# A token tower with attention and routed experts: spread slots in the attention, four row buffers and Silu in the experts

### Which function is being tuned?

```python
def encoder(x, ...):                      # six layers: attention, layernorm, relu ffn, layernorm
    ...
def _L0_attn_ref(x, Wq, bq, Wk, bk, Wv, bv, Wo, bo):
    q = (x @ Wq + bq).reshape(B, S, nh, hd)
    k = (x @ Wk + bk).reshape(B, S, nh, hd)
    v = (x @ Wv + bv).reshape(B, S, nh, hd)
    scores = jnp.einsum('bqhd,bkhd->bhqk', q, k) / jnp.sqrt(jnp.asarray(hd, x.dtype))
    scores = jnp.where(band[None, None, :, :], scores, -jnp.inf)
    attn = jax.nn.softmax(scores, axis=-1)
    out = jnp.einsum('bhqk,bkhd->bqhd', attn, v).reshape(B, S, Hs)
    return out @ Wo + bo

def _L0_ffn_ref(hidden_states, w_gate, w1_e, w3_e, w2_e, w1_s, w3_s, w2_s):
    weights, idx = _gate(x, w_gate)       # grouped top-k: 4 of 16 experts per token
    combine = (jax.nn.one_hot(idx, E, dtype=x.dtype) * weights[..., None]).sum(1)
    g = jax.nn.silu(jnp.einsum('th,efh->tef', x, w1_e))
    u = jnp.einsum('th,efh->tef', x, w3_e)
    routed = jnp.einsum('tef,ehf,te->th', g * u, w2_e, combine)
    shared = _swiglu(x, w1_s, w3_s, w2_s)
    return (routed + shared).reshape(shape)

h = encoder(x)
h = h + attention(_layernorm(h))
h = h + experts(_layernorm(h))
```

### What does the change do?

In the attention, the norm of a sequence's four tiles (`x_shift` on VectorE, `x_norm` on ScalarE) goes from slot r = -5 to one tile in each of the slots -8 to -5, behind the rest of ScalarE's slot; the projections go to one or two per slot: query 0 | key 0, query 1 | key 1 in slots -3 to -1, and values 0 to 3 in slots 0 to 3. In the experts, tanh on ScalarE and two operations of VectorE become Silu on ScalarE and one product on VectorE; rows get four buffers, which take the place of two tiles of the attention, and the first four row loads go ahead of the late weights; the loads of the sums go from SyncE's queue (one a step, steps 12 to 19) to ScalarE's (one in four steps, steps 10 to 38).

```diff
             def x_norm(w, i):
-                act_e.wait_ge(nb_ready, w)
+                act_e.wait_ge(nb_ready, 4 * w - 4 + i + 1)
                 ...
                 for w, r in active(slot):
-                    if w > 0 and r == -5:
-                        for i in range(TT):
-                            x_norm(w, i)
                     if r == -4:
                         xT_high(w, 0)
                         xT_high(w, 1)
                     if r == -3:
                         query(w, 0)
+                    if r == -2:
                         key(w, 0)
-                    if r == -2:
-                        values(w, 0)
                         query(w, 1)
                     if r == -1:
                         key(w, 1)
-                        values(w, 1)
-                    if r in (1, 3):
-                        values(w, (r + 3) // 2)
+                    if r in range(TT):
+                        values(w, r)
                     ...
+                for w, r in active(slot):
+                    if w > 0 and r + 8 in range(TT):
+                        x_norm(w, r + 8)
...
-            def x_shift(w):
-                dve.wait_ge(rs_ready, 4 * w)
+            def x_shift(w, i):
+                dve.wait_ge(rs_ready, 4 * w - 4 + i + 1)
                 dve.wait_ge(x_ready, 4 * w)
-                dve.scalar_tensor_tensor(out=nb[:, :], in0=mv[:, :, 0], scalar=-1.0, in1=rs[:, :], op0=ALU.mult,
-                                         op1=ALU.mult).then_inc(nb_ready, 1)
+                dve.scalar_tensor_tensor(out=nb[:, i:i + 1], in0=mv[:, i, 0:1], scalar=-1.0, in1=rs[:, i:i + 1],
+                                         op0=ALU.mult, op1=ALU.mult).then_inc(nb_ready, 1)
...
# TensorE: project() and values() go to the same slots, with waits to match
...
-        xb = [sb(f"xb{i}", [P, 2, D]) for i in range(3)]
+        xb = [buf[:, i:i + 2, :] for buf in (both.y, both.x) for i in (0, 2)]
...
             def load_rows(n):
-                wait(sp, xT_ps, n - 2)
+                wait(sp, xT_ps, n - 3)
                 ...
-                sp.dma_start(xb[n % 3][:, :, :], src).then_inc(x_in[n % 3], 16)
+                sp.dma_start(xb[n % 4], src).then_inc(x_in[n % 4], 16)
...
-            load_rows(0)
+            for n in range(4):
+                load_rows(n)
             for e in range(LATE, EXPERTS):
                 load_expert(sp, ins, SHARED + e, late_raw[:, e - LATE, :], late_in)
-            load_rows(1)
-            load_rows(2)
             ...
             for q in range(STEPS + 2):
-                if q + 3 < ROW_SETS:
-                    load_rows(q + 3)
+                if q + 4 < ROW_SETS:
+                    load_rows(q + 4)
                 if 0 <= q - 2 < PAIRS:
                     store_z(q - 2)
-                if q - 12 in range(BATCH):
-                    load_sums(q - 12)
...
             def tanh(q):
                 act_e.wait_ge(h_ps, q + 1)
                 wait(act_e, act_ready, q - 1)
-                act_e.activation(th[q % 2][:, :, :], ps_h[q % 2][:, :, 0, :], ACT.Tanh, scale=0.5).then_inc(tanh_ready, 1)
+                act_e.activation(th[q % 2][:, :, :], ps_h[q % 2][:, :, 0, :], ACT.Silu).then_inc(tanh_ready, 1)
...
+            def load_sums(w):
+                if w == 0:
+                    act_e.wait_ge(late_ready, 1)
+                    act_e.wait_ge(sh_lo_ready, 1)
+                act_e.dma_start(acc[:, TT * w:TT * w + TT, :], h_dram[w, :, :, :]).then_inc(acc_in, 16)
...
+                if q - 10 in range(0, 4 * BATCH, 4):
+                    load_sums((q - 10) // 4)
                 if 0 <= q < STEPS:
                     tanh(q)
...
             def silu_times_up(q):
                 dve.wait_ge(tanh_ready, q + 1)
-                dve.scalar_tensor_tensor(out=th[q % 2][:, :, :], in0=th[q % 2][:, :, :], scalar=1.0,
-                                         in1=ps_h[q % 2][:, :, 0, :], op0=ALU.add, op1=ALU.mult).then_inc(silu_ready, 1)
-                dve.wait_ge(silu_ready, q + 1)
                 wait(dve, aT_ps, q - 1)
-                dve.scalar_tensor_tensor(out=act_f[q % 2][:, :, :], in0=th[q % 2][:, :, :], scalar=0.5,
-                                         in1=ps_h[q % 2][:, :, 1, :], op0=ALU.mult, op1=ALU.mult).then_inc(act_ready, 1)
+                dve.tensor_tensor(act_f[q % 2][:, :, :], th[q % 2][:, :, :], ps_h[q % 2][:, :, 1, :],
+                                  ALU.mult).then_inc(act_ready, 1)
```

More of the change, by code:

```diff
@@ L946, in sem @@
             return self.all[-1]
-        self.x_in, self.z_stored, self.back_in = ([sem(f"{n}{i}") for i in range(3)]
-                                                  for n in ("x_in", "z_stored", "back_in"))
+        self.x_in = [sem(f"x_in{i}") for i in range(4)]
+        self.z_stored, self.back_in = ([sem(f"{n}{i}") for i in range(3)] for n in ("z_stored", "back_in"))
         self.to_go_in, self.gone, self.acc_in, self.out_done = sem("to_go_in"), sem("gone"), sem("acc_in"), sem("out_done")
@@ L1583, in _ @@
                 for w, r in active(slot):
-                    if w > 0 and r == -5:
-                        x_shift(w)
+                    if w > 0 and r + 8 in range(TT):
+                        x_shift(w, r + 8)
                     if r == -4:
@@ L1624, in project @@
                 elif c == 1:
-                    pe.wait_ge(v_ready, 4 * w + 1)
+                    pe.wait_ge(q_ready, 2 * w + 1)
                 if w == 0:
@@ L1634, in values @@
             def values(w, n):
-                pe.wait_ge(*((q_ready, 2 * w + 1), (q_ready, 2 * w + 2), (k_ready, 2 * w + 2),
+                pe.wait_ge(*((k_ready, 2 * w + 2), (q_ready, 2 * w + 2), (v_ready, 4 * w + 1),
                              (v_ready, 4 * w + 2))[n])
@@ L2062, in turn_rows @@
             def turn_rows(n):
-                pe.wait_ge(x_in[n % 3], 16 * (n // 3 + 1))
+                pe.wait_ge(x_in[n % 4], 16 * (n // 4 + 1))
                 wait(pe, xT_lo, n - 1)
@@ L2066, in turn_rows @@
                     for i in range(2):
-                        m = pe.transpose(ps_x[n % 2][:, k, i * P:(i + 1) * P], xb[n % 3][:, i, k * P:(k + 1) * P],
+                        m = pe.transpose(ps_x[n % 2][:, k, i * P:(i + 1) * P], xb[n % 4][:, i, k * P:(k + 1) * P],
                                          ident[:, :])
```

### What did one profiled run look like?

One profiled execution on the slowest core, in us unless ns is written; L12 is line 12 of the kernel. 1 busy time (PEld: TensorE's weight loads), 2 busy tenths in 40 slices (PEclk: granted clock), 3 DMA queues, 4 the chain that ended last, 5 costly groups with the idle time before them and its releaser, 6 DMA issues. The chain is left out here.

```text
span 2715.5 us, 57930 instructions
## 1 busy us (share of the span) xinstructions
PE 2482.1 (91%) x20168; PEld 2260.3 (83%) x20168; DVE 2047.0 (75%) x5262; ACT 1312.7 (48%) x2229; POOL 1445.3 (53%) x1326
## 2 busy tenths in 40 slices
PE   4999999999999999999999999968999878389997
PEld 3899989998999899998999899857777766389887
DVE  5777787778777877778777877746677776556878
ACT  2555555555555555555555555436444333256542
POOL 6555565567655655566655655543212246272645
PEclk8999999999999999999999999979999997699999
DMA  5110011101110111002100002021011013496854
GB/s 129 69 38 34 18 53 47 46 20 53 47 45 17 22 59 46 31 20 69 46 31 13 23 16 78 12 67 54 33 41 40 25 65 111 165 315 202 253 171 159
DMA packets 130735, 189.19 MB, mean 70 GB/s; under 512 B 13680, under 2 KB 105200, under 8 KB 130544
## 3 DMA queue, kind: packets, MB, share of 16 engines
q1 hardware_dynamic: 116720, 148.87, 16.3%
q0 software_dynamic: 13824, 37.77, 4.6%
HBM read 85.92 MB, written 74.97 MB: 59 GB/s over the span
## 5 line engine op out<-in xcount | busy, mean ns | idle before, releaser
L318 POOL TENSOR_TENSOR hid_lo<-hid,hid_hi 128x512 fp32r<-128x512 f32 x384 | 512.5, 1348 | 50.6 <-ACT hid_hi L413 49.8
L408 ACT ACTIVATE hid<-ps_hid,b 128x512 f32<-128x512 f32 x384 | 264.7, 689 | 424.3 <-PE ps_hid L36 335.7
L34 PE MATMUL ps_hid<-w_hi,hid_lo 128*128 128x256 f32 x1536 | 449.0, 292 | 3.6 <-POOL hid_lo L318 3.6
L35 PE MATMUL ps_hid<-w_lo,hid_hi 128*128 128x256 f32 x1536 | 436.4, 284 | 0.0
L36 PE MATMUL ps_hid<-w_hi,hid_hi 128*128 128x256 f32 x1536 | 435.7, 284 | 0.0
L340 POOL TENSOR_TENSOR rs<-ve,minus_half 128x1 f32<-128x1 f32 x192 | 130.6, 680 | 512.4 <-DVE ve L611 511.9
L34 PE MATMUL ps_hid<-h1T_hi,w_lo 128*128 128x512 f32 x768 | 307.1, 400 | 10.4 <-ACT hid L408 8.4
L34 PEld LDWEIGHTS ps_hid<-w_hi,hid_lo 128*128 128x128 f32 x1536 | 295.8, 193 | 15.3 <-issue 11.2
L35 PE MATMUL ps_hid<-h1T_lo,w_hi 128*128 128x512 f32 x768 | 302.7, 394 | 0.0
L36 PE MATMUL ps_hid<-h1T_hi,w_hi 128*128 128x512 f32 x768 | 301.3, 392 | 0.0
L35 PEld LDWEIGHTS ps_hid<-w_lo,hid_hi 128*128 128x128 f32 x1536 | 296.0, 193 | 0.0
(11 more groups left out here) (292 smaller groups left out, 7068.8 us busy)
## 6 DMA issues: line engine op xcount, KB each, us to landing
hraw<-state SPq DMA_DIRECT2D x48, 512.0 KB, 3.0
sorted_x<-zeros SPq DMA_DIRECT2D x20, 1024.0 KB, 5.5
f_xb<-sorted_x SPq DMA_DIRECT2D x80, 256.0 KB, 4.2
sorted_z<-f_zb SPq DMA_DIRECT2D x80, 256.0 KB, 3.5
w_raw<-in_w SPq DMA_DIRECT2D x12, 1024.0 KB, 10.1
w_raw<-in_moe SPq DMA_DIRECT2D x48, 128.0 KB, 2.3
y_dram<-a_y SPq DMA_DIRECT2D x8, 512.0 KB
w_raw<-y_dram SPq DMA_DIRECT2D x8, 512.0 KB, 6.3
```

What stands on the lines that cost most here:

```text
L34: pe.matmul(out, a[1], b[0], start=first, stop=False)
L35: pe.matmul(out, a[0], b[1], start=False, stop=False)
L318: pool.tensor_tensor(hid_lo[:, f, :], hid[f % 2][:, :], hid_hi[:, f, :].bitcast(F32), ALU.subtract).then_inc(hid_lo_ready, 1)
L408: act.activation(hid[f % 2][:, :], ps_hid[f % 2][:, :], ACT.Relu, bias=b1[:, f:f + 1]).then_inc(hid_ready, 1)
```

### How long did it take before?

| | |
|---|---|
| time, median of 3 runs | 2716.16 us (2714.78 to 2725.0) |
| profiled execution: its own time, its span | 2717.54 us, 2715.5 us |
| busy over the span | PE 91%, DVE 75%, POOL 53%, ACT 48% |

### Faster or slower?

| | before | after |
|---|---|---|
| time, median | 2717.15 us (2714.78 to 2725.0) | 2676.4 us (2673.99 to 2677.63) |
| span of the profiled execution | 2715.5 us | 2675.2 us |

What follows compares the result with a forecast made beforehand. TensorE was taken to bound both changed stages, with short waits. The terms, 14 + 7 + 7 + 3 + 1 - 3 = 29 us gained, gave 2687 us, with a range of 2670 to 2705 us.

Steps and rivals of the forecast that it cites:

- The loop through VectorE: Shared experts: of two 0.42 us operations leaving VectorE per pair, only one is on the loop; 0.45 us for 16 pairs, 7 us.
- That step: Routed steps with combining: TensorE is idle 5 us in 100 us, of which the change gains 3 us.
- Loads of rows and sums: Experts' first part: the fourth buffer and thinned loads remove nearly all of TensorE's 8.0 us of row waits, 7 us.
- the term for the stage: Attention: spread norms and projections save half of TensorE's 30.5 us wait for ScalarE's copy of the turned probabilities, 14 us.
- The feared counter-effect: Attention: values' copies ahead of the probabilities' copy cost 19 us, cancelling the 14 us; 2720 us; chance of slower 0.03.
- the norms as the larger one: Attention: one norm per slot takes about 1.5 us out of that slot, one projection less about 0.6 us in two others.
- The late weights: Very start of the experts: late weights go behind three more row loads, about 3 us lost.
- Silu's own cost: Experts' activation on ScalarE: Silu was expected to take as long as tanh.

### Why was the prediction right on the side and 12 us short?

**The main cause.** The largest part of the 41 us is the shorter activation on VectorE: one product instead of two operations of 0.42 us each. With tanh and both operations put back into the kernel after, the experts' stages took 366.8 us instead of 348.6 us, 18.2 us more, and the whole kernel took 2697.67 us, 0.8% slower than after when each is compared with the kernel before beside it. The other 7.5 us in the experts (374.4 less 366.8 us) came with the fourth row buffer and the spread loads of the sums. This split holds in that order only: Silu and the one product put alone into the kernel before shortened the experts' stages by 11.4 us. The last 14.6 us of the 40.3 us between the two profiled executions were won before the experts' first low part: 11.0 us in the attention and 3.6 us before its first scores were there, of which 2.7 us were there at the end of the unchanged encoder. That end differs by 3.7 us (1790.5 to 1794.2 us) between kernels with the same encoder, so these 2.7 us are not the change's.

**The loop through VectorE: the mechanism was right, but it was not applied to all steps.** The forecast had, for the steps of the shared experts, a loop: the low part of the rows on VectorE, matmuls, activation, product, the low part of the product and the combining on VectorE, then the next rows' low part. Only one of the two operations taken out of a pair of steps lies on that path: 0.45 us a pair. A pair went from 6.22 to 5.77 us. The forecast took 16 pairs, 7 us; only about 12 pairs combine, and the stage gave 5.5 us. For the 17 pairs of routed steps in which VectorE also combines results (the steps 46 to 80) it took 3 us instead, from the 5 us in 100 us that TensorE was not busy. That step failed. A loop with the same combining limits these pairs: they went from 6.30 to 5.84 us, the stage gave 8.2 us, and with tanh put back alone it took 107.0 us against 107.4 us before. TensorE's busy time hid it. In the page the ends of matmuls are modelled, so that a short wait can lie inside the busy time: in one pair before, the first product began 0.67 us after the start of the transposes ahead of it in one step and 0.36 us in the other, and no idle time is marked between them in either. The kernel after shows it more strongly: from 2474 to 2571 us TensorE is busy for 97.0 of 97 us at 5.84 us a pair, although a pair without combining takes 5.58 us. The distance between the same operation in two steps would have told it: before, 6.30 us a pair with combining against 5.90 us without (2.85 and 3.05 us).

**Loads of rows and sums: right.** Expected were 7 us of the 8.0 us of waits for row loads. With the old activation, the fourth buffer and the spread loads took the steps 12 to 30, in which the sums are loaded, from 61.8 to 53.8 us: 8.0 us. The other 1.5 us of the 9.5 us that these steps gave are the shorter activation's. Both parts of the edit were needed: with the sums put back in a burst on SyncE's queue these steps lost 4.6 us, with three buffers instead of four 5.5 us. What the forecast did not see is how much the depth matters once the steps are shorter. In the steps 46 to 80 the new loading brought 0.4 us with the old activation (107.4 to 107.0 us), but three buffers instead of four cost 4.4 us with the new one, and another 1.9 us in the steps 30 to 46.

**The alternating steps: not forecast.** Before, every second step without combining took about 3.05 us instead of 2.85 us; after, nearly all take about 2.80 us. With Silu alone in the kernel before, steps 30 to 46 took 44.8 us instead of 47.5 us; with tanh put back in the kernel after they took 47.3 us. So it is the activation that decides this. A likely reason is in the trace: in every second step TensorE's queue reads the next four experts' numbers (0.33 us and four register operations of 0.15 us). Before, in one such step, this ended at 2463.7 us, and the next transposes began at 2463.83 us, behind 0.27 us of idle time that is marked as issue. After, in one such step, it ended at 2439.3 us, and the transposes began at 2439.68 us without idle time. With the shorter activation the queue may get to the reading earlier; that reason is argued from the order of the queue, not shown by itself. The stage itself gave only 1.7 us (47.5 to 45.8 us), as one of its steps after took 3.72 us.

**The attention: the right wait, but not all of it was gained.** Expected were 14 us, a little under half of the 30.5 us that TensorE waited for ScalarE's copy of the turned probabilities. From 1820 to 2280 us that wait fell by 13.9 us, from 32.5 to 18.6 us. TensorE's idle time over the stage fell by 9.9 us (91.2 to 81.3 us), and the stage by 11.0 us. So the size of the wait was met, but the term for the stage was too large, and luck has a part in how near it came. The change brought a wait that the forecast did not name: the second query's products follow the first key's in one slot and wait for ScalarE's copy of that key, 6.1 us in all. The feared counter-effect, the values' copies ahead of the probabilities' copy in four slots a sequence, was to take all 14 us, and it did not. Of the two parts the forecast had the norms as the larger one. The wait for the copy is 26.8 us with the four norms put back into one slot and 25.8 us with the projections put back, about alike. But TensorE's idle time over the stage is 83.6 us with the norms and 89.8 us with the projections put back, and the kernels took about 5 us and 8 us more than after. So the projections were worth at least as much.

**The late weights: a smaller loss.** Three more row loads ahead of them were to cost 3 us. The first step took 12.8 us instead of 11.7 us, but the first twelve steps together took 47.2 us instead of 47.3 us. With the same order of loads and the norms put back, the first step took 11.7 us, so that even the 1.1 us is not shown to be the loads'.

**Silu's own cost: as expected.** Silu takes 0.384 us where tanh took 0.385 us. One table load of 1.283 us came in, 14.6 us ahead of the first Silu, and none between Silu and the copies of each step:

```profile
L1937 ACT ACTIVATE f_th<-f_ps_h x112: 383/384/385, 2342.7 to 2661.3; 128x256 f32<-128x256 f32 x112
L1937 ACT ACT_TABLE_LOAD  x1: 1283/1283/1283, 2328.1 to 2328.1; - x1
```

The Trainium skill, in "ScalarE activation tables: per-element evaluation and per-set limits", section "What a function is on this engine", says that the function doesn't change an activation's cost and that functions of different sets are one table load of 1283 ns apart. The trace agrees with both.

### What carries over to other kernels?

Where two engines pass work back and forth in program order, measure the distance between the same operation in successive steps, not the busy share: a step longer than the bare work of the busiest engine means a loop, and only what lies on that loop is gained. When one operation leaves such a loop, check every stage in which the loop runs, also the ones where the busiest engine looks full. And when a step gets faster, try the deeper prefetch again, also where it brought nothing beside the slower step.

### What had not been expected of the hardware

The same attention code took 505.7, 506.1, 506.6 and 511.8 us in four profiled executions. TensorE's idle time in it was steady, 80.1 to 81.3 us; its busy time for the same 5851 matmuls was not, 424.8 us in one and 431.4 us in another, at a mean granted clock of 0.91 and 0.89. A difference of 5 us between two single traces is therefore no evidence for a change in this stage, while the idle time and the sum of the wait for ScalarE's copy (17.8 to 18.6 us in the four) can be compared.
